# The last additions write the output rows into another, gapless buffer, from which they are stored

## The diff under test

The eight additions read their rows in `wh` as before, and write them to `rows`, a view of the whole of `raw` as 64 rows of 256 elements per partition without gaps. Each store reads 8 rows there, 8 KB in one piece per partition, where it read 8 pieces of 1 KB, 1,028 bytes apart. The side of the output in memory, 8 KB in one piece per partition and store, is as it was.

```
+        rows = raw[:, :, :, :].rearrange("p u g w -> p (u g w)").rearrange("p (l d) -> p l d", d=D)
+
         def store_out(sp, ready, stored):
 
             for i in range(OB):
                 sp.wait_ge(ready, i + 1)
-                sp.dma_start(out_kl[:, i * OW:(i + 1) * OW, :], wh[:, i * OW:(i + 1) * OW, 0:D]).then_inc(stored, 16)
+                sp.dma_start(out_kl[:, i * OW:(i + 1) * OW, :], rows[:, i * OW:(i + 1) * OW, :]).then_inc(stored, 16)
 
         def add_offsets(dve, mm, off, ready):
...
             for i in range(OB):
-                part = wh[:, i * OW:(i + 1) * OW, 0:D]
-                v.tensor_tensor(part, part, w1[:, :].rearrange("p (o d) -> p o d", o=1).to_broadcast([P, OW, D]),
+                v.tensor_tensor(rows[:, i * OW:(i + 1) * OW, :], wh[:, i * OW:(i + 1) * OW, 0:D], w1[:, :].rearrange("p (o d) -> p o d", o=1).to_broadcast([P, OW, D]),
                                 ALU.add).then_inc(ready, 1)
```

## The program it belongs to

```
x = x + gat(layernorm(x), adj, W, a)        # softmax over adj > 0, elu; x is 8192 x 256, adj 8192 x 8192

h = lstm(layernorm(x))                      # 4*256 gates, one step per node
g = argmax(h @ W_lin.T + b_lin, axis=-1)    # 0 or 1 per node
w = g * h
inc = cumsum(w)                             # over the nodes
prefix, suffix = inc - w, inc[-1] - inc
x = x + 2 * h + prefix * fw_att + suffix * bw_att
```

## Where the time went without the edit

| | |
|---|---|
| time, median of 3 runs | 2663.62 us (2663.55 to 2664.0) |
| time of the profiled execution | 2661.07 us |
| its span, first to last instruction | 2659.4 us |
| PE busy | 2526.7 us (95%) |
| DVE (VectorE) busy | 2378.8 us (89%) |
| ACT (ScalarE) busy | 2128.8 us (80%) |
| POOL (GpSimd) busy | 322.8 us (12%) |
| HBM read, written | 314.44 MB, 54.85 MB |

### Its profile

How to read it: one execution, slowest core, us unless ns; L and a number is a source line. 1 busy time by engine, 2 the same in 40 slices (tenths; PEclk the granted TensorE clock), 3 DMA queues, 4 the chain that set the end, 5 groups by cost and what they waited for, 6 DMA issues and landing times. The chain is left out here.

```text
span 2659.4 us, 39509 instructions
## 1 busy us (share of the span) xinstructions
PE 2526.7 (95%) x10690; PEld 1947.4 (73%) x10690; DVE 2378.8 (89%) x3594; ACT 2128.8 (80%) x3244; POOL 322.8 (12%) x486
## 2 busy tenths in 40 slices
PE   7699999999999999999999999999999999997883
PEld 6477777877777778777777777777777777775552
DVE  7799999999999999999999999999999999993887
ACT  4688888888888888888888888888888888882662
POOL 5300000000000000000111111111111111212000
PEclk9899999999999999999999999999999999998997
DMA  9455555566555555665555665556655556651533
GB/s 228 107 132 135 134 135 140 142 150 150 142 134 134 134 138 143 149 150 140 131 131 142 146 154 132 130 130 146 154 143 132 130 142 146 152 149 36 174 119 129
DMA packets 106213, 369.81 MB, mean 139 GB/s; under 512 B 23936, under 2 KB 57216, under 8 KB 73280
## 3 DMA queue, kind: packets, MB, share of 16 engines
q1 hardware_dynamic: 91840, 322.45, 50.6%
q0 software_dynamic: 13920, 46.41, 4.6%
q10 hardware_dynamic: 416, 0.52, 0.1%
HBM read 314.44 MB, written 54.85 MB: 139 GB/s over the span
## 5 line engine op out<-in xcount | busy, mean ns | idle before, releaser
L1094 PE MATMUL ps_o<-wh,turnd 128*128 128x257 f32 x8192 | 1849.8, 381 | 11.8 <-DVE turnd L865 11.8
L1094 PEld LDWEIGHTS ps_o<-wh,turnd 128*128 128x128 f32 x8192 | 1536.6, 190 | 284.1 <-issue 50.0
L693 ACT ACTIVATE ex<-raw,small 128x512 f32<-128x512 f32 x1024 | 677.3, 709 | 166.1 <-DVE small L851 166.1
L697 ACT ACTIVATE raw<-raw,small 128x512 f32<-128x512 f32 x1024 | 676.2, 708 | 0.0
L828 DVE CUSTOM_DVE_ANT_0 raw<-t_sb,raw 128x2048 f32<-128x2048 f32 x256 | 583.3, 2279 | 95.0 <-ACT raw L683 87.0
L683 ACT ACTIVATE raw<-raw,small 128x2048 f32<-128x2048 f32 x256 | 504.5, 1995 | 167.6 <-DMA raw<-adj 164.0
L858 DVE TENSOR_TENSOR raw<-ex,raw 128x1024 f32<-128x1024 f32 x512 | 611.9, 1210 | 29.2 <-ACT raw L697 26.3
L865 DVE STREAM_TRANSPOSE turnd<-raw 128x2048 f32<-128x2048 f32 x256 | 590.0, 2305 | 2.7
L1115 PE MATMUL ps_g<-wih,xnT 128*128 128x512 f32 x512 | 233.2, 599 | 0.6 <-ACT xnT L708 0.6
L1124 PE MATMUL ps_g<-whh,hT 128*128 128x512 f32 x512 | 230.2, 592 | 1.2 <-ACT xp L715 1.2
L1115 PEld LDWEIGHTS ps_g<-wih,xnT 128*128 128x128 f32 x512 | 98.0, 192 | 98.3 <-issue 93.5
(11 more groups left out here) (187 smaller groups left out, 1651.6 us busy)
## 6 DMA issues: line engine op xcount, KB each, us to landing
raw<-adj SPq DMA_DIRECT2D x1024, 256.0 KB, 8.8
xp_dram<-xp POOLq DMA_DIRECT2D x64, 512.0 KB, 2.9
raw<-xp_dram SPq DMA_DIRECT2D x30, 512.0 KB, 3.7
wh<-x SPq DMA_DIRECT2D x32, 256.0 KB, 11.8
x_in<-x SPq DMA_DIRECT2D x64, 128.0 KB, 6.9
x_dram<-x POOLq DMA_DIRECT2D x64, 128.0 KB, 2.5
out<-wh SPq DMA_DIRECT2D x8, 1024.0 KB, 7.7
base_dram<-base POOLq DMA_DIRECT2D x34, 128.0 KB, 4.5
```

The costliest lines, as they stand in the source:

```text
L693: nc.scalar.activation(ex[:, h, g % 2, :], raw[:, u, g, c * W:(c + 1) * W], ACT.Exp, bias=BOUND1[u][:, g:g + 1], scale=1.0)
L697: last = nc.scalar.activation(piece, piece, ACT.Exp, bias=BOUND2[u][:, g:g + 1], scale=SLOPE)
L1094: last = nc.tensor.matmul(ps_o[u][:, 0:D + 1], turnd[:, c % 2, b * P:(b + 1) * P], wh[:, c * BQ + b, 0:D + 1], start=c == 0 and b == 0, st ...
```

## Expected

The prediction took the DMA engines moving the last stores to bound the end; additions unchanged, nothing added to the path, the move 4.6 us shorter: 2663.6 - 4.6 = 2659.0 us, range 2657.2 to 2662.2.

## Timing with the edit

Change in run time: -0.23%.

The changed kernel takes 2657.73 us (median of 17 runs, 2655.07 to 2660.76), the kernel before 2663.96 us (median of 17 runs, 2661.13 to 2666.25). The ratio is 0.9977 with a 95% interval of 0.997 to 0.9984: faster by 0.23%, 6.2 us between the medians, the interval 4.3 to 8.0 us.

A forecast was written before the change was run, and what follows sets the result against it.

The forecast's parts named there:

- What bounds the end: At the kernel's end, the DMA engines moving stored data set the time, not VectorE, whose eight last additions keep 2.2 us each.
- The rate: Last eight stores: from near 340 GB/s to 408 or slightly better, shortening the 24.7 us move by 4.6 us.
- The end of the move: After the last stores' data has moved, until about 2657.1, some 2.3 us of completion follow.
- a rate of 433 GB/s is needed to gain 0.2%: For the last stores, passing 0.2% (5.3 us) takes 433 GB/s or more; no row reaches the 435 GB/s ceiling.
- The case called likeliest: Whole kernel: time within 0.2% of the kernel before, chance 0.58, against 0.36 for faster and 0.06 for slower.
- The reason: In the last stores, fewer and longer pieces, 1,024 of 8 KB for 8,192 of 1 KB, shorten the move.
- The rival: Last stores in 8 KB pieces fall to the adjacency loads' 229 GB/s: move 37 us, time about 2676; slower given 0.06.

## Afterwards

### Why the prediction was nearly right, and where its size was off

**Main cause.** The stores set the end of the kernel, and each piece that a store reads costs the DMA engines a fixed time beside its bytes (10.5 ns here, worked out below). Replacing 8,192 pieces of 1 KB with 1,024 of 8 KB raised the rate from 340 to about 419 GB/s. With the new buffer kept and only the pieces cut back to 1 KB, the kernel took 2662.81 us (0.9998 of the time before, 0.9988 to 1.0008): nothing of the gain was left. The change took 2657.73 us against 2663.96 us, 0.9977 (0.997 to 0.9984).

**What bounds the end: right.** The prediction took the DMA engines, and not VectorE, as the bound. The eight last additions took 17.7 us before and after, and with their duration unchanged the stretch from the first of them to the end fell from 30.3 to 24.3 us.

**The rate: right in size, in part by luck.** The prediction took the 408 GB/s of loads in 4 KB rows as the nearest row and went a little above it: 4.6 us less for the move, which is 417 GB/s. Measured: 418 to 419 GB/s, so the 8.39 MB of the eight stores take 20.0 us and not 24.7, 4.7 us less. The step above 408 had no row behind it; it was a guess that came out.

**The end of the move: mis-sized.** The prediction put 2.3 us behind the move down as completion and kept them. Only 0.9 us of them were completion. In the other 1.4 us, from 2657.1 to 2658.5 in the trace of the kernel before, two and then one of the 16 DMA engines were still moving data, as a DMA share of 0.13 and then 0.07 in slices of 0.2 us says. With 8 KB pieces all engines are done within 0.2 us of each other, and about 1.3 us more are saved: 4.7 + 1.3 = 6.0 us. That is the term that was left out: 4.6 us were forecast, 6.2 us came. It also spoils the claim that a rate of 433 GB/s is needed to gain 0.2%: 419 GB/s gave 0.23%. The case called likeliest, a gain within 0.2%, was therefore not the one that the median shows, though the interval of the gain, 0.16 to 0.30%, has both; the time lay in the range.

**The reason: only a part of it.** The prediction spoke of length alone. Pieces of 1 KB kept in the new buffer, but moved by 128 bytes so that each begins at a multiple of 256 bytes in its partition, gave 386 GB/s and 26.2 us from the first addition to the end: 4.1 of the 6.0 us without any longer piece. Seven kernels with the new buffer, differing in the length of the pieces and in their starts, fit one rule within 3 GB/s, a time for each KB and a time for each piece, the latter smaller where the piece starts at a multiple of 256 bytes:

| pieces | start within 256 bytes | GB/s | first addition to end, us |
|---|---|---|---|
| 1 KB, the kernel before | 1,028 bytes apart | 340 | 30.3 |
| 1 KB | 128 | 339 | 30.3 |
| 1 KB | 252 | 340 | 30.4 |
| 1 KB | 0 | 386 | 26.2 |
| 2 KB | 128 | 379 | 26.9 |
| 8 KB, the change | 128 | 418 | 24.3 |
| 8 KB | 252 | 416 | 24.2 |
| 8 KB | 0 | 428 | 23.8 |

With 16 engines side by side, 339 GB/s is 48.3 ns for a piece of 1 KB and 419 GB/s is 312.8 ns for one of 8 KB. The difference, 264.5 ns for 7 KB, is 37.8 ns for each KB, and 10.5 ns are left for each piece. That gives 381 GB/s for 2 KB, where 379 were measured. At even starts, 386 and 428 GB/s (42.4 and 306.2 ns) give the same 37.7 ns for each KB, and 4.7 ns for each piece. So an uneven start, at the two offsets tried, costs about 6 ns for each piece, and having a piece at all about 5 ns. The change kept an uneven start (the new buffer begins 128 bytes past a multiple of 256) and gained by paying the 10.5 ns an eighth as often. 37.7 ns for each KB is 435 GB/s, the rate that endless pieces would reach by this fit.

The Trainium skill, DMA: Bandwidth & Descriptors, Specifications, has a ceiling of 435 GB/s; the fit of these runs comes out at it, and the fastest of them reached 428. By the same page of the Trainium skill, How a descriptor splits into AXI transactions, an uneven start costs more the further it lies from the boundary below it (an estimate from its rule for 1 KB: 36 beats at 128 bytes and 40 at 252). The runs agree that an uneven start costs, 339 GB/s against 386, and not on the growth: 339 and 340 GB/s.

**The rival: did not come.** The prediction's slower case was that 8 KB stores run at the 229 GB/s of the adjacency loads. They ran at 418, so 8 KB pieces alone don't hold a transfer to 229. What holds the adjacency loads was not tried.

**What stays open.** Why two engines straggle with uneven 1 KB pieces, by 0.6 and 1.4 us, and not with even ones, the trace doesn't tell. With uneven 2 KB pieces it is 0.3 us at most, with 8 KB under 0.1.

### What to carry to other kernels

Where stores or loads hold the end with a full DMA share, divide the bytes by the rate and ask what a piece costs: here 10.5 ns for each piece with an uneven start, 4.7 ns with an even one, beside 37.7 ns for each KB. With a pitch that is no multiple of 256 bytes, such as rows of 257 floats, nearly every row starts unevenly and pays; when short pieces can't be joined, starting them at multiples of 256 bytes gave two thirds of the gain here. Don't read the end of a move off the mean share: it is the last of 16 engines that lets the kernel go, and slices of 0.2 us show it.

### What the runs showed that was not expected

- An even start of a 1 KB piece is worth more than doubling its length: 340 to 386 GB/s from moving the rows by 128 bytes, 339 to 379 GB/s from doubling the length.
- A start 252 bytes past a multiple of 256 costs no more than one 128 bytes past it (340 and 339 GB/s).
- Uneven 1 KB pieces also leave two of the 16 DMA engines behind by 0.6 and 1.4 us at the end of 8.39 MB; with even 1 KB pieces all end within 0.15 us.
